# Transposes on TensorE written as plain matmuls against an identity, with fp32 results in PSUM

## The diff under test

The transposes of k (4 groups of 8 for a tile), of the attention output, of the layernorm's result and of the gates become plain matmuls with an identity as the moving operand. Their results stand in PSUM as fp32 in place of bf16, so each group of eight takes a whole buffer. The k transposes go over `quad[0]` to `quad[3]` in place of the four banks of `quad[0]` and `quad[1]`. The attention transposes take both banks of `quad[0]` in place of its second. The layernorm's result is cast to bf16 by ACT first and transposed in bf16, where it was transposed in fp32.

```diff
--- before.py
+++ after.py
@@ -126,6 +126,7 @@
     attn_bfp = [sb(f"attnb{j}", [128, 1024], BF16) for j in range(2)]
     attnT_bfp = [sb(f"attnTb{j}", [128, 1024], BF16) for j in range(2)]
     x1f = sb("x1f", [128, 4096], F32)
+    x1c_bf = sb("x1c_bf", [128, 1024], BF16)
     x1t_bf = sb("x1t_bf", [128, 4096], BF16)
     o_sb = [sb(f"osb{j}", [128, 1024], F32) for j in range(2)]
     S_f = sb("S_f", [64, 1040], F32)
@@ -306,6 +307,7 @@
         feed_weight(slot)
 
     xt_cast = [0] * KB
+    x1c_free = [[]]
     xtl_free = [[], []]
     xtbf_free = [[]]
     x0_dma = [0, 0]
@@ -425,26 +427,24 @@
 
         B.wait("PE", "cdv", v_idb)
         for c in range(CPS):
-            qi = c % 2
-            bank = c // 2
-            B.waits("PE", qwait(qi, (bank,)))
+            qi = c
+            B.waits("PE", qwait(qi))
             vpe = None
             for f in range(KB):
                 B.wait("PE", "cdv", kt_done[f])
-                fn = lambda e, c=c, f=f, qi=qi, bank=bank: e.transpose(
-                    qbf[qi][:, bank * 1024 + f * 128: bank * 1024 + (f + 1) * 128],
+                fn = lambda e, c=c, f=f, qi=qi: e.matmul(
+                    quad[qi][:, f * 128:(f + 1) * 128],
                     kt_bf[:, f * 512 + c * 128: f * 512 + (c + 1) * 128],
-                    id_bf[:])
+                    id_bf[:], start=True, stop=True)
                 if f < KB - 1:
                     B.op("PE", fn)
                 else:
                     vpe = B.op("PE", fn, inc="cpe")
             B.wait("DVE", "cpe", vpe)
-            vd = B.op("DVE", lambda e, c=c, qi=qi, bank=bank: e.tensor_copy(
-                ktm_bf[:, c * 1024:(c + 1) * 1024],
-                qbf[qi][:, bank * 1024:(bank + 1) * 1024]), inc="cdv")
+            vd = B.op("DVE", lambda e, c=c, qi=qi: e.tensor_copy(
+                ktm_bf[:, c * 1024:(c + 1) * 1024], quad[qi][:]), inc="cdv")
             ktm_done[c] = ("cdv", vd)
-            qset(qi, (bank,), [("cdv", vd)])
+            qset(qi, (0, 1), [("cdv", vd)])
 
         for c in range(CPS):
             qi = c % 2
@@ -718,21 +718,22 @@
     def tail_chunk(s, c, attn_evs):
         g = 4 * s + c
         j = c % 2
-        B.waits("PE", qwait(0, (1,)))
+        B.waits("PE", qwait(0))
         B.waits("PE", attn_evs)
         B.wait("PE", "cdv", v_idb)
         vat = None
         for f in range(KB):
-            fn = lambda e, f=f, j=j: e.transpose(
-                qbf[0][:, 1024 + f * 128: 1024 + (f + 1) * 128],
-                attn_bfp[j][:, f * 128:(f + 1) * 128], id_bf[:])
+            fn = lambda e, f=f, j=j: e.matmul(
+                quad[0][:, f * 128:(f + 1) * 128],
+                attn_bfp[j][:, f * 128:(f + 1) * 128], id_bf[:],
+                start=True, stop=True)
             if f < KB - 1:
                 B.op("PE", fn)
             else:
                 vat = B.op("PE", fn, inc="cpe")
         B.wait("ACT", "cpe", vat)
         vae = B.op("ACT", lambda e, j=j: e.activation(
-            attnT_bfp[j][:], qbf[0][:, 1024:2048], AF.Copy), inc="cac")
+            attnT_bfp[j][:], quad[0][:], AF.Copy), inc="cac")
         B.wait("PE", "cac", vae)
         B.waits("PE", qwait(0, (0,)))
         B.waits("PE", wready[3])
@@ -792,18 +793,24 @@
     def tail_b(s, c):
         vx1 = tail_state[c]
         j = c % 2
-        B.wait("PE", "cdv", vx1)
+        B.wait("ACT", "cdv", vx1)
+        B.waits("ACT", x1c_free[0])
+        vcast = B.op("ACT", lambda e, c=c: e.activation(
+            x1c_bf[:], x1f[:, c * 1024:(c + 1) * 1024], AF.Copy), inc="cac")
+        B.wait("PE", "cac", vcast)
         B.waits("PE", qwait(0))
-        B.wait("PE", "cdv", v_idf)
+        B.wait("PE", "cdv", v_idb)
         vxt = None
         for f in range(KB):
-            fn = lambda e, f=f, c=c: e.transpose(
+            fn = lambda e, f=f: e.matmul(
                 quad[0][:, f * 128:(f + 1) * 128],
-                x1f[:, c * 1024 + f * 128: c * 1024 + (f + 1) * 128], id_f32[:])
+                x1c_bf[:, f * 128:(f + 1) * 128], id_bf[:],
+                start=True, stop=True)
             if f < KB - 1:
                 B.op("PE", fn)
             else:
                 vxt = B.op("PE", fn, inc="cpe")
+        x1c_free[0] = [("cpe", vxt)]
         B.wait("ACT", "cpe", vxt)
         vxe = B.op("ACT", lambda e, c=c: e.activation(
             x1t_bf[:, c * 1024:(c + 1) * 1024], quad[0][:], AF.Copy),
@@ -851,12 +858,12 @@
         B.wait("PE", "cdv", vwb)
         B.wait("PE", "cac", veg)
         B.wait("PE", "cdv", vneg)
-        vtr = B.op("PE", lambda e, c=c: e.transpose(
-            qbf[0][0:8, 0:128], w_bfs[:, c * 8:(c + 1) * 8], id_bf[:]),
-            inc="cpe")
+        vtr = B.op("PE", lambda e, c=c: e.matmul(
+            quad[0][0:8, 0:128], w_bfs[:, c * 8:(c + 1) * 8], id_bf[:],
+            start=True, stop=True), inc="cpe")
         B.wait("DVE", "cpe", vtr)
         vev = B.op("DVE", lambda e, c=c: e.tensor_copy(
-            wT_all[:, c * 128:(c + 1) * 128], qbf[0][0:8, 0:128]), inc="cdv")
+            wT_all[:, c * 128:(c + 1) * 128], quad[0][0:8, 0:128]), inc="cdv")
         wT_done[c] = vev
         qset(0, (0,), [("cdv", vev)])
```

## What the kernel has to compute

```python
# layer 1: x = layernorm(x + attention(x)); 16 heads of 64, chunks of 128 tokens
q, k = elu(x @ Wq.T + bq) + 1, elu(x @ Wk.T + bk) + 1
v = x @ Wv.T + bv
# per head and chunk, S and z are the running state:
scores = where(tril, q @ k.T, 0)
num = scores @ v + q @ S
den = sum(q * (cumsum(k) + z))
out = num / den
S, z = S + k.T @ v, z + sum(k)
y = out @ Wo.T + bo
# layer 2: x = layernorm(x + moe(x)); 8 experts, the best 2 of each token weighted by their gates
gates = softmax(x @ gate_w.T + gate_b)
top_gates, top_idx = top_k(gates, 2)
moe = sum(top_gates * (x @ expert_w[top_idx].T + expert_b[top_idx]))
```

## Where the time went without the edit

| what | value |
|---|---|
| device time, median of 3 runs | 2897.91 us (2895.54 to 3062.7) |
| profiled execution | 2911.54 us, span of its slowest core 2910.0 us |
| PE matmul busy | 1947.0 us, 67% |
| DVE busy | 979.9 us, 34% |
| ACT busy | 507.6 us, 17% |
| mean granted TensorE clock | 0.777 to 0.790 of full, by core |
| chain that ended last | PE 54%, DMA 14%, DVE 13%, ACT 9%, issue 8% |
| span 1240 to 1268 us (V projection) | PE busy 25.47 us, granted clock 0.94 |
| span 1313 to 1330 us (chunk loop) | PE busy 8.30 us, granted clock 0.60 |
| span 1380 to 1400 us (chunk loop) | PE busy 9.58 us, granted clock 0.50 |
| span 1500 to 1600 us (experts) | PE busy 91.46 us, granted clock 0.97 |

### Profiler output for the unedited kernel

The page is one execution under the profiler, slowest core; times in us unless marked ns, Lnnn a source line. Parts: engine busy times, 40 slices in busy tenths (PEclk is TensorE's granted clock), DMA queues, the critical chain, the costliest instruction groups (busy, mean ns, idle before and its releaser), DMA issues.

```text
span 2910.0 us, 26453 instructions; the slowest of 8 cores (2871.9 to 2910.0 us)
## 1 busy us (share of the span) xinstructions
PE 1947.0 (67%) x10144; PEld 937.2 (32%) x10144; DVE 979.9 (34%) x1456; ACT 507.6 (17%) x654; POOL 143.6 (5%) x265
## 2 busy tenths in 40 slices
PE   1454554754798459964598457974599557974596
PEld 0232221332343324432244323433244333433242
DVE  0233222333333423333233433343233433334233
ACT  1321111221003210122103210132102210032100
POOL 1000000000000000000000000000000000000000
PEclk8676787975799659976699668986699658996687
DMA  5530365420334113330233203340134203340031
GB/s 179 206 130 15 132 230 215 167 80 8 116 123 152 44 51 123 136 110 15 85 136 127 80 25 127 117 159 15 58 145 145 80 8 116 130 160 30 30 122 52
DMA packets 63346, 303.93 MB, mean 104 GB/s; under 512 B 8172, under 2 KB 8428, under 8 KB 43766
## 3 DMA queue, kind: packets, MB, share of 16 engines
q1 hardware_dynamic: 34326, 163.80, 16.2%
q0 software_dynamic: 28896, 138.43, 12.7%
HBM read 260.26 MB, written 41.94 MB: 104 GB/s over the span
## 4 chain that ended last, share of the span: by engine, by line
PE 54%; DMA 14%; DVE 13%; ACT 9%; issue 8%; DVEq 1%; POOL 0%; ACTq 0%; SPq 0%; POOLq 0%
PE q L899 27%; PE q L743 6%; PE q L379 5%; DMA wb<-ewT 4%; DMA wb<-escr 4%; PE q L457 4%; DMA xtl<-xT 3%; PE q L749 2%; PE q L463 2%; PE q L800 2%; PE q L562 2%; ACT L828 1%; DVE x1f L763 1%; DVE x1f L884 1%; DVE S_f L634 1%
## 5 line engine op out<-in xcount | busy, mean ns | idle before, releaser
L899 PE MATMUL q<-wb,x1t_bf 128*128 128x512 bf16 x4096 | 955.4, 398 | 107.9 <-DVE x1f L884 57.5
L899 PEld LDWEIGHTS q<-wb,x1t_bf 128*128 128x128 bf16 x4096 | 414.4, 102 | 648.1 <-issue 249.5
L913 DVE SCALAR_TENSOR_TENSOR x1f<-q,w_all,x1f 128x1024 f32<-128x1024 f32 x256 | 327.9, 1282 | 495.3 <-PE q L899 495.3
L379 PE MATMUL q<-xt_bf,wb 128*128 128x512 bf16 x1024 | 241.9, 393 | 127.9 <-DMA wb<-escr 44.6
L743 PE MATMUL q<-wb,attnTb 128*128 128x512 bf16 x512 | 184.9, 541 | 80.2 <-ACT attnTb L734 80.2
L379 PEld LDWEIGHTS q<-xt_bf,wb 128*128 128x128 bf16 x1024 | 100.8, 100 | 264.1 <-issue 157.5
L402 ACT ACTIVATE etmp<-q,bqc_s 128x512 f32<-128x512 f32 x64 | 44.9, 701 | 805.3 <-PE q L379 797.0
L196 POOL DMA_DIRECT2D wb<-escr x126 | 67.2, 533 | 1777.7 <-PE q L899 788.5
L562 PE MATMUL q<-qt_bf,ktz 128*128 128x128 bf16 x512 | 53.3, 287 | 141.8 <-DVE qtz L540 141.8
L763 DVE TENSOR_TENSOR x1f<-q,x0c 128x1024 f32<-128x1024 f32 x32 | 39.2, 1224 | 299.4 <-PE q L749 299.4
L800 PE MATMUL q<-id_f,x1f 128*128 128x128 f32 x256 | 60.9, 418 | 104.3 <-DVE x1f L783 63.8
(11 more groups left out here) (83 smaller groups left out, 1605.3 us busy)
## 6 DMA issues: line engine op xcount, KB each, us to landing
wb<-escr SPq DMA_DIRECT2D x70, 1024.0 KB, 5.3
wb<-escr POOLq DMA_DIRECT2D x70, 1024.0 KB, 7.6
wb<-ewT SPq DMA_DIRECT2D x16, 2048.0 KB
escr<-wb SPq DMA_DIRECT2D x12, 2048.0 KB, 8.1
xtl<-xT POOLq DMA_DIRECT2D x64, 256.0 KB, 3.1
x0c<-x POOLq DMA_DIRECT2D x32, 512.0 KB, 4.4
out<-osb POOLq DMA_DIRECT2D x32, 512.0 KB, 3.0
wb<-escr SPq DMA_DIRECT2D x56, 256.0 KB, 2.9
```

What stands on the lines that cost most here:

```text
L379: fn = lambda e, src=src, k=k, f=f: e.matmul(quad[2 + (f % 4) // 2][:, ((f % 4) % 2) * 512:((f % 4) % 2 + 1) * 512], src[:, k * 1024 + f * ...
L899: fn = lambda e, src=src, k=k, c=c, qi=qi, hh=hh: e.matmul(quad[qi][:, hh * 512:(hh + 1) * 512], x1t_bf[:, c * 1024 + k * 128: c * 1024 + ...
L913: e.scalar_tensor_tensor(x1f[:, c * 1024:(c + 1) * 1024], quad[qi][:], w_all[:, c * 8 + e_i: c * 8 + e_i + 1], x1f[:, c * 1024:(c + 1) * 1 ...
```

## Expected

The prediction took one serial chain of small PE, ACT and DVE steps as the bound; its terms summed to +1.6 us a tile, about +13 us over eight tiles, taken as 11 us: 2909 us, 8 in 10 between 2870 and 2945 us.

## On the chip

The kernel now needs 0.68% more time.

| | kernel before | changed kernel |
|---|---|---|
| device time, median of 10 runs | 2896.88 us | 2914.7 us |
| ratio, 95% interval | 1 | 1.0068 [1.0055, 1.0082] |
| profiled execution, span of the slowest core | 2910.0 us | 2913.5 us |
| span of a core, median of the eight | 2884.5 us | 2906.6 us |

In some executions the cores of one die run at a lower clock and the time is some per cent longer; the ratios here compare the other executions alone, so they are not quotients of the medians. The change makes the kernel slower by 0.68%, about 20 us (0.0068 x 2897). The forecast was 2909 us, 11 us more than the 2897.91 us known then. Each kernel was traced in one execution.

What follows compares the result with a forecast made beforehand.

Steps and rivals of the forecast that it cites:

- allowance for the first tile: Whole kernel: the first tile has other waits, so about +13 us for eight tiles was taken as 11 us.
- One serial chain of small steps bounds the loop: Where the change acts: PE, ACT and DVE hand chunks on in turn; a change counts by what it adds there.
- Chunk 0, forecast +1.9 us a tile: Router, chunk 0: cast 1.01, hand-over 0.3 and transposes 1.02 us follow the mask products, less 0.44: about +1.9 us.
- Chunk 1, forecast -0.9 us: Router, chunk 1: the cast hides under the scores, with shorter bf16 transposes: -0.9 us a tile.
- Chunks 2 and 3, forecast +0.2 us each: Router, chunks 2 and 3: the cast stands on the chain, +0.2 us each.
- The attention transposes, forecast +0.5 us a tile: Attention transposes wait for the state add to leave bank 0: about +0.15 us in three chunks, +0.5 us a tile.
- The k transposes, forecast -0.3 us a tile: Before the V projection: four buffers free it from the copies, DVE's copies get dearer; -0.3 us in a middle tile.
- The way to the other side: Output projection: plain matmuls keep TensorE's clock up, up to 2 us less in 32 chunks, about 2840 us; over 2% faster 0.06.

## Review

### Why the prediction was right in direction and too small in size

The forecast took the chunk loop for a serial chain of small steps and added up, for a middle tile, what the change lengthens or shortens of it: +1.9 us in the router of chunk 0, -0.9 us in chunk 1, +0.2 us each in chunks 2 and 3, +0.5 us for the attention transposes, -0.3 us for those of k. That is +1.6 us a tile and, with an allowance for the first tile, +11 us (2909 us, 8 in 10 between 2870 and 2945 us). Measured were 2914.7 us and a ratio of 1.0068, about +20 us.

**The main cause is the new cast's place in ACT's program order, in chunk 0 of every tile.** There the masked copies of k for the next scores stand first on ACT, and the cast is issued behind them, although its input is ready some 4.6 us before they begin (issued ahead of them, the cast began 4.62 us before they did). Cast, transposes and the hand-overs from engine to engine then follow the masked copies one after the other, where the fp32 transposes had run on PE beside them. From the start of the layernorm's apply (DVE's write of `x1f`, L784) to the router's eviction (ACT's copy of the transposes out of PSUM) it is 9.92 us in place of 7.63 us, and to the bias add behind the router (L891) 17.68 us in place of 15.08 us: 20.4 us over eight tiles. Three measurements show it: with the router's part alone put back the ratio was 0.9997 [0.9976, 1.0019]; with the cast alone added to the kernel before it was 1.0082 [1.0061, 1.0102]; and with the whole change kept but the cast issued ahead of the masked copies it was 1.0011 [0.9992, 1.0031], against 1.0068 [1.0055, 1.0082] for the change.

**"One serial chain of small steps bounds the loop": right.** PE was busy for less time (65.46 us of one tile's loop before, 61.36 us after with 4 of 455 records missing) and the kernel got slower. With the cast ahead PE was busy for 61.79 us, and that loop was as short as before, 128.57 us against 128.90 us (1047.5 us against 1043.9 us for the loops of eight tiles; 1071.9 us in the changed kernel): what counted was each step's place in the chain.

**Chunk 0, forecast +1.9 us a tile: the mechanism right, the term mis-sized; it measured +2.60 us.** The forecast took ACT to be free at 1317.89 and the eviction to begin at 1318.33, and subtracted 0.44 us of slack. There was none. The chain of waits of the kernel before breaks the masked copies off at 1317.89, when the wait for the transposes was over, and puts the rest down to "issue":

```profile
1316.23 1.66 ACT ktz L527 x2
1317.89 0.43 issue
```

ACT's timeline has the pair of masked copies whole:

```profile
1316.23 2.19 ACT L527 ACTIVATE ktz<-kt_bf,pmask_s 128x1024 bf16<-128x1024 bf16 x2 [5.91 <-PE q L562]
1318.33 1.00 ACT L808 ACTIVATE x1t_bf<-q 128x1024 bf16<-128x1024 f32 x1
```

The masked copies run to 1318.42 and the eviction starts as they drain. So the full 1.04 us of cast and 1.25 us of idle ACT, for hand-over and transposes, are added: +2.29 us. Another 0.21 us comes from the bias of the gates (two instructions of PE), which the forecast left out. It took 0.33 us and now takes 0.54 us, as it does in the other chunks. The line of before:

```profile
1319.81 0.33 PE q L820 x2
```

Over tiles 1 to 6 and all cores the granted clock from chunk 0's apply to its bias add was 0.60 in the mean before and is 0.50, its lower level (1.2 GHz), throughout in the changed kernel. PE's timeline now:

```profile
1328.14 1.01 PE L805 MATMUL q<-id_bf,x1c_bf 128*128 128x128 bf16 x8 [3.38 <-ACT x1c_bf L798]
1330.41 0.35 PE L822 MATMUL q<-gwT_b,x1t_bf 128*128 128x8 bf16 x8 [1.26 <-ACT x1t_bf L815]
```

Before, PE did the transposes right behind the scores and was idle for 1.63 us ahead of the gate matmuls; now it is idle for 3.38 us ahead of the transposes and for another 1.26 us behind them. With the cast ahead of the masked copies the clock of this stretch is 0.59 and the 0.21 us are back too. Last, 0.07 us for the copy of the gates, whose source is now fp32 in PSUM, 279 ns in place of 213 ns. The sum is 2.57 of the 2.60 us.

**Chunk 1, forecast -0.9 us: right, a little too good.** The cast is hidden under the scores and the bf16 transposes are shorter. Apply to eviction fell by 0.85 us, less 0.07 us for the gates' copy; apply to bias add fell by 0.74 us a tile (5.9 us over eight).

**Chunks 2 and 3, forecast +0.2 us each: +0.40 us.** The cast took 1.05 us and its hand-over to PE 0.25 us, where 0.15 us had been allowed; apply to eviction went from 3.00 to 3.33 us. The rest is the gates' copy.

**The attention transposes, forecast +0.5 us a tile: the wait right, the cost not seen in the time.** They now wait for the state add to leave the first bank, and the eviction begins 1.25 us behind the add in place of 1.07 us: 0.18 us in three chunks of a tile, so +0.5 us. But with them put back alone the ratio was 1.0067 [1.005, 1.0085], no different from the change's, although the chunk loops of its trace were 7.1 us shorter.

**The k transposes, forecast -0.3 us a tile: right in direction, the size no sharper than the spread.** The stretch from the end of k's activation to the last v eviction fell by 2.7 us over eight tiles, 1.3 us of it in the first. In the traces of the three other kernels with the new k transposes it fell by 1.5 to 3.8 us, and by 0.6 us with the old ones and the cast alone. DVE's copies went from 687 to 1213 ns each:

```profile
L444 DVE CAST ktm_bf<-q 128x1024 bf16<-128x1024 f32 x32 | 36.9, 1213 | 0.0
```

By the Trainium skill, page "VectorE: DVE Perf Modes", section "Why PSUM operands drop a tier", a PSUM operand keeps DVE out of its fastest mode, and an fp32 one leaves it no fast mode at all; the two durations agree in direction, 1.77 times as long for fp32. Their cost doesn't show here: the k transposes now go over four buffers in place of two, and PE's idle time ahead of the V projection, put down to these copies, went from 15.3 to 12.6 us all the same.

**The way to the other side, "plain matmuls keep the clock up": not so.** By it the output projection would have shortened by up to 2 us in each of 32 chunks, to about 2840 us (2898 less 64 is 2834 us). The output projections of a tile took 32.46 us before, 32.68 us in the changed kernel and 32.70 us with the cast alone and all transposes left as transposes; with the attention transposes alone put back they took 32.57 us. The hoped-for 2 us in each chunk aren't there. Nor does the clock of the chunk loops differ: by core 0.595 to 0.607 in the changed kernel and 0.596 to 0.603 with the cast alone, whose transposes are all transposes. The Trainium skill, page "TensorE: Matmul & The Clock Gate", section "Part 4: PE-mode transpose", says that a transpose doesn't count as a busy TensorE for the clock in the same way. No run here isolates that rule, but a gain by it does not appear when all of them are made matmuls.

**The sum.** Forecast +11 us on the 2898 us then known (2909 us), measured +20 us; by the traces' stretches it is +26.4 us against a forecast sum of +13 us. Scaled to eight tiles, the chunk 0 term alone was 5.2 us short (20.4 against 15.2), and chunks 2 and 3 3.9 us (7.1 against 3.2). Chunk 1 came 1.3 us less favourable (-5.9 against -7.2). The stretches with the attention transposes and output projections of chunks 1 to 3 grew by 8.0 us, where 4 us had been forecast for the wait of all three: two of the three waits lie in these stretches and account for about 2.9 us, and the projections, which the forecast left unchanged, for 4.6 us (chunk 1 +1.6, chunk 2 +2.9, chunk 3 +0.2 us over eight tiles, medians over the cores). The allowance of 2 us for the first tile was of the right kind: there these stretches grew by 2.0 us, in each of the others by 3.5 us in the mean.

### What to carry to other kernels

A faster instruction on one engine that needs a preparing step on another is paid by the place of that step in the other engine's program order: issue it where its input is ready and its engine waits, ahead of any longer work that the engine has for someone else. Here that order alone decided between a ratio of 1.0068 and one of 1.0011 [0.9992, 1.0031]. And before a gap of the chain is taken as slack, read the engine's own timeline: here the chain broke off two overlapping instructions 0.53 us before the second one's end and called most of the rest "issue".

### What the runs showed of the hardware that was not expected

Eight fp32 transposes of 128x128 take 1.96 us at the lower clock and eight bf16 ones 1.02 us. Written as plain matmuls against an identity the bf16 ones take as long, 1.03 us for eight.

The granted clock of the chunk loops fell where the cast stood behind the masked copies, and not with PE's busy time. Over tiles 1 to 6 it was 0.614 to 0.622 by core before and 0.595 to 0.607 with the change. With the change kept but the cast issued ahead of the masked copies it was 0.618 to 0.620, although PE was busy for 61.79 us of one tile's loop, against 65.46 us before at the same clock (slowest cores). In chunk 0's router the clock was at its upper level for part of the time before (0.60 in the mean from apply to bias add) and with the cast ahead (0.59), where PE goes from the scores to the transposes without a gap; in the changed kernel, where it waits 3.38 us between them, it was 0.50.

The output projections tell a second story, which stays open. Those of a tile took 31.60 us with the router's transposes alone put back to fp32 (no cast), 32.24 us with bf16 transposes and the cast ahead, and 32.68 us with bf16 transposes and the cast behind; on single cores the first and the last don't overlap (31.1 to 32.0 against 32.2 to 33.0 us). Chunk 2's alone, which stand behind the router of chunk 1, took 7.55, 7.98 and 8.10 us, and 7.82 us before. So the shorter bf16 transposes go with slower matmuls behind them; whether it is the missing work on PE or the changed spacing isn't shown. Over the six cores with complete records the projection's matmuls take 527 ns in the mean with the router put back, 537 ns before and 545 ns in the changed kernel. The line of the slowest core with the router put back:

```profile
L744 PE MATMUL q<-wb,attnTb 128*128 128x512 bf16 x512 | 180.4, 531 | 42.2 <-ACT attnTb L735 42.2
```

Where the attention transposes have their old form and place, the router's change from fp32 to bf16 moves the projections by only 0.24 us (32.46 to 32.70 us, within the spread of the cores), against 1.08 us where they are late and plain. Why stays open: whether it is their form or that they now stand closer to the projection wasn't tried.
